# Row copies per slot, a second embedding buffer, a reordered opening and dense rows padded to 128 in a DLRM tower

**Profile.** One profiled execution on the slowest core, in us unless ns is written; L12 is line 12 of the kernel. 1 busy time (PEld: TensorE's weight loads), 2 busy tenths in 40 slices (PEclk: granted clock), 3 DMA queues, 4 the chain that ended last, 5 costly groups with the idle time before them and its releaser, 6 DMA issues.

```text
span 2872.0 us, 26506 instructions
## 1 busy us (share of the span) xinstructions
PE 2460.0 (86%) x8848; PEld 1625.8 (57%) x8848; DVE 2329.7 (81%) x1747; ACT 1432.3 (50%) x1689; POOL 2051.8 (71%) x1812
## 2 busy tenths in 40 slices
PE   0496898979889797996989899798997979899898
PEld 0254565646556565664656556465664656566565
DVE  1396797978889787996888799787987988799896
ACT  0153454645445454553545455454554545455454
POOL 6286777777777777876777787777877777785555
PEclk9798999999999999998999999999999999999998
DMA  3777677778858778787778868778787877878771
GB/s 99 201 179 185 152 193 192 184 194 195 211 151 204 192 183 207 179 209 169 176 202 195 214 160 205 193 180 207 183 207 180 193 196 184 211 177 213 186 173 37
DMA packets 120822, 527.94 MB, mean 184 GB/s; under 512 B 21390, under 2 KB 47134, under 8 KB 80289
## 3 DMA queue, kind: packets, MB, share of 16 engines
q1 hardware_dynamic: 100164, 520.12, 71.8%
q0 software_dynamic: 19968, 5.15, 2.7%
q10 hardware_dynamic: 552, 0.97, 0.1%
HBM read 518.29 MB, written 57.68 MB: 201 GB/s over the span
## 4 chain that ended last, share of the span: by engine, by line
PE 43%; POOL 20%; DMA 15%; DVE 12%; issue 8%; ACT 1%; SPq 1%; POOLq 0%; DVEq 0%; ACTq 0%
PE z L665 15%; DMA xs<-copies 15%; POOL low L381 11%; PE z L681 10%; PE z L674 8%; PE z L675 8%; DVE prod L570 7%; POOL emb L368 6%; DVE low L586 3%; DVE pp L578 2%; POOL total L391 1%; ACT high L502 1%; PE side L642 1%; PE side L640 1%; PE side L646 1%
## 5 line engine op out<-in xcount | busy, mean ns | idle before, releaser
L381 POOL TENSOR_TENSOR low<-prod,high 128x512 fp32r<-128x512 f32 x1024 | 1296.7, 1290 | 626.2 <-ACT high L502 552.1
L502 ACT ACTIVATE high<-prod 128x1024 fp32r<-128x1024 f32 x512 | 542.0, 1059 | 583.5 <-DVE prod L570 564.5
L506 ACT ACTIVATE high<-pp 128x1024 fp32r<-128x1024 f32 x512 | 525.7, 1027 | 502.1 <-DVE pp L578 499.3
L368 POOL DMA_INDIRECT emb<-in_tbl,ids_sb x624 | 594.8, 953 | 167.0 <-issue 130.7
L570 DVE TENSOR_TENSOR prod<-xs,y 128x1536 f32<-128x1536 f32 x256 | 447.6, 1748 | 242.9 <-DMA xs<-copies 236.5
L586 DVE TENSOR_TENSOR low<-pp,high 128x1024 fp32r<-128x1024 f32 x512 | 623.2, 1217 | 2.2 <-ACT high L506 2.2
L570 DVE TENSOR_TENSOR prod<-xa,y 128x1536 f32<-128x1536 f32 x256 | 447.8, 1749 | 115.9 <-PE z L665 88.1
L674 PE MATMUL z<-high,w1h 128*128 128x512 f32 x1024 | 521.3, 509 | 0.0
L674 PE MATMUL z<-high,w2h 128*128 128x512 f32 x1024 | 510.7, 499 | 0.0
L681 PE MATMUL z<-low,w1h 128*128 128x512 f32 x1024 | 299.0, 409 | 225.4 <-DVE low L586 201.0
L665 PE MATMUL z<-prod,w0f 128*128 128x512 f32 x896 | 401.1, 596 | 24.0 <-DVE prod L570 24.0
(11 more groups left out here) (44 smaller groups left out, 1907.8 us busy)
## 6 DMA issues: line engine op xcount, KB each, us to landing
xa<-copies SPq DMA_DIRECT2D x128, 1280.0 KB, 21.9
xs<-copies SPq DMA_DIRECT2D x128, 1280.0 KB, 11.1
x_rot<-rows_dram SPq DMA_DIRECT2D x63, 1638.0 KB
copies<-scratch SPq DMA_DIRECT2D x128, 320.0 KB
x_rep<-rows_dram SPq DMA_DIRECT2D x63, 234.0 KB
emb<-in_tbl,ids_sb POOLq DMA_INDIRECT x624
rows_dram<-scratch SPq DMA_DIRECT2D x16, 480.0 KB
scratch<-x_t SPq DMA_DIRECT2D x16, 256.0 KB, 7.9
```

The costliest lines, as they stand in the source:

```text
L368: nc.gpsimd.indirect_dma_start(emb[:, f * D:(f + 1) * D], None, tables[f], bass.IndirectOffsetOnAxis(ids_sb[:, n % 2, f:f + 1], 0)).then_i ...
L381: ins = nc.gpsimd.tensor_tensor(low[:, k % RING_L, i], prod[:, k % RING_S, nf + i], high[:, k % RING_H, i].bitcast(FP32), ALU.subtract)
L502: nc.scalar.activation(high[:, k % RING_H, 0:np_], prod[:, k % RING_S, nf:nf + np_], ACT.Copy).then_inc(high_p, 1)
L506: nc.scalar.activation(high[:, k % RING_H, np_:np_ + nd], pp[:, 0:nd], ACT.Copy).then_inc(high_d, 1)
```

**Old kernel.**

- median of 3 runs: 2884.89 us (2881.56 to 2885.55)
- the profiled execution's own time: 2873.82 us
- span of the profile: 2872.0 us
- TensorE matmul busy: 2460.0 us (86%)
- VectorE busy: 2329.7 us (81%)
- GpSimd busy: 2051.8 us (71%)
- ScalarE busy: 1432.3 us (50%)
- DMA moved: 527.94 MB, mean 184 GB/s

**Reference program.**

```python
e = stack([tbl_f[ids[:, f]] for f in range(39)], axis=1)     # (2048, 39, 16)
x0 = xk = e
for idx, (W, b) in enumerate([(w0, b0), (w1, b1), (w2, b2)]):
    z = relu(einsum('bhd,bkd,hks->bsd', x0, xk, W) + b[None, :, None])   # s = 128
    if idx != 2:
        xk, out = z[:, :64], z[:, 64:]
    else:
        out = z
    direct.append(out)
logit = sum(concatenate(direct, axis=1), axis=-1)            # (2048, 256)
h = concatenate([logit, dense_ctx], axis=1)                  # dense_ctx: (2048, 16)
h = relu(h @ W_top1 + b_top1)
h = relu(h @ W_top2 + b_top2)
y = h @ W_top3
```

**Change tried.** The copies of a block's rows, four in a row before, are issued one per slot, two slots ahead of their use, behind the loads of `x`. `emb` gets two buffers with a semaphore each, so that look-ups of a block need not wait for the transposes of the block before; they are spread over all four slots by a table of look-ups per step, and 24 of the second block's go ahead of the first step. In the opening the SyncE queue loads the first row tiles alone (ScalarE's queue loaded part of them before), with one semaphore for each of the three chunks; all four parts of `x` of slot 0 come ahead of the ordered rows and of the second copy. The dense rows and their weights are padded from 16 to 128 rows with zeros.

```diff
 def x_steps(n):
-    first = 4 * STEPS * n - 2 * STEPS
-    return (first + 7, first + 10) if n == 1 else (first - 3, first)
+    return 4 * STEPS * n - 2 * STEPS - 3, 4 * STEPS * n - 2 * STEPS
...
+LOOKUPS_IN_STEP = (1, 2, 1, 0, 1, 1, 1, 1, 1, 1, 0)
+EARLY = 24
 def lookup_steps(n):
-    begin, end = x_steps(n - 1)[1] + 4 if n > 1 else 2, x_steps(n)[0] - 4
-    return [begin + f * (end - begin) // F0 for f in range(F0)]
+    if n == 1:
+        return [max(f - EARLY, 0) for f in range(F0)]
+    begin, end = x_steps(n - 1)[0] - 4, x_steps(n)[0] - 4
+    return [t for t in range(begin, end) for _ in range(LOOKUPS_IN_STEP[t % STEPS])][:F0]
...
-        emb = sb("emb", [128, F0 * D])
+        emb = sb("emb", [128, 2, F0 * D])
-        wt1d_sb = sb("wt1d_sb", [DENSE, U1])
-        dense_sb = sb("dense_sb", [DENSE, 128])
+        wt1d_sb = sb("wt1d_sb", [128, U1])
+        dense_sb = sb("dense_sb", [128, 128])
...
             load_rep(0)
-            first_rot(sp, range(T0 // 2))
+            for i in range(3):
+                load_first_rot(i)
             copy_rows(0, 0)
+            for c in range(4):
+                load_x(0, c)
             order_rows(0)
-            for c in range(2):
-                load_x(0, c)
-            for q in range(1, DQ):
-                copy_rows(0, q)
+            copy_rows(0, 1)
             for g in range(SLOTS):
-                if g == 3:
-                    order_rows(1)
-                    for q in range(DQ):
-                        copy_rows(1, q)
                 if g % 4 == 3:
                     load_dense(g // 4)
                 if g + 1 < SLOTS:
                     load_rep(g + 1)
                     load_rot(g + 1)
-                if g % 4 == 2 and 2 < g and g + 2 < SLOTS:
+                if g % 4 == 2 and g + 2 < SLOTS:
                     n = (g + 2) // 4
                     x_to_scratch(n)
                     if n + 2 < BT:
                         load_ids(n + 2)
-                load_x(g, 2)
-                load_x(g, 3)
+                if g > 0:
+                    load_x(g, 2)
+                    load_x(g, 3)
                 if g + 1 < SLOTS:
                     if g == 0:
                         sp.wait_ge(low_weights, 3)
                     load_x(g + 1, 0)
                     load_x(g + 1, 1)
-                if g % 4 == 2 and g + 2 < SLOTS:
-                    n = (g + 2) // 4
-                    if n == 1:
-                        x_to_scratch(1)
-                        load_ids(3)
-                    else:
+                if g + 2 < SLOTS:
+                    n, q = (g + 2) // 4, (g + 2) % 4
+                    if q == 0:
                         order_rows(n)
-                        for q in range(DQ):
-                            copy_rows(n, q)
+                    copy_rows(n, q)
...
             for f in range(F0):
                 lookup(0, f)
+            pool.wait_ge(ids_in[1], 16)
+            for f in range(EARLY):
+                lookup(1, f)
...
-                        pool.wait_ge(side_ready, side_count("x", n - 1, 1))
+                        pool.wait_ge(side_ready, side_count("x", n - 2, 1))
...
-                    if t % STEPS == 0:
-                        dve.wait_ge(rot_in, (g + T0) * 16)
-                        dve.wait_ge(x0_ready, g + 1)
+                    if g == 0:
+                        dve.wait_ge(first_rot_in[t], 16 * nf)
+                    elif t % STEPS == 0:
+                        dve.wait_ge(rot_in, g * 16)
+                    dve.wait_ge(x0_ready, g + 1)
...
+            nc.vector.memset(wt1d_sb[:], 0.0)
+            nc.vector.memset(dense_sb[:], 0.0)
```

More of the change, by code:

```diff
@@ L117, in side_count @@
     return next(place for place, *rest in SIDE_OF.values() if rest == [kind, n, i])
+LOOKUPS_IN_STEP = (1, 2, 1, 0, 1, 1, 1, 1, 1, 1, 0)
+EARLY = 24
 def lookup_steps(n):
-    begin, end = x_steps(n - 1)[1] + 4 if n > 1 else 2, x_steps(n)[0] - 4
-    return [begin + f * (end - begin) // F0 for f in range(F0)]
+    if n == 1:
+        return [max(f - EARLY, 0) for f in range(F0)]
+    begin, end = x_steps(n - 1)[0] - 4, x_steps(n)[0] - 4
+    return [t for t in range(begin, end) for _ in range(LOOKUPS_IN_STEP[t % STEPS])][:F0]
+assert all(len(lookup_steps(n)) == F0 for n in range(1, BT))
 LOOKUPS = {}
@@ L127 @@
     for _f, _t in enumerate(lookup_steps(_n)):
-        LOOKUPS.setdefault(_t, []).append((_n, _f))
+        if _n > 1 or _f >= EARLY:
+            LOOKUPS.setdefault(_t, []).append((_n, _f))
 def build(nc, ids, tables, dense_t, w0a, w0b, w1, w2, biases, wt1, wt1d, wt2, wt3, bt1, bt2,
@@ L196, in build @@
         ids_in = [sem(f"ids_in{b}") for b in range(2)]
-        gathered = sem("gathered")
+        gathered = [sem(f"gathered{b}") for b in range(2)]
         ident_in = sem("ident_in")
@@ L207, in build @@
         rep_in = sem("rep_in")
+        first_rot_in = [sem(f"first_rot_in{i}") for i in range(3)]
         rot_in = sem("rot_in")
@@ L229, in build @@
         block = ctx.enter_context(nc.Block())
[L231 to L238, removed]
         def x_tiles(g, c):
@@ L277, in load_rep, with load_first_rot @@
                 sp.dma_start(x_rep[0:3 * F0], rows.unsqueeze(1).to_broadcast([F0, 3, C])).then_inc(rep_in, 16)
+            def load_first_rot(i):
+                _, first, nf, _, _ = CHUNKS[i]
+                rows = scratch[0]
+                for t in range(first, first + nf):
+                    windows = bass.AP(tensor=rows.tensor, offset=rows.offset + t * D * 128,
+                                      ap=[[D * 128, F0], [T0 * D * 128, 3], [1, C]])
+                    sp.dma_start(x_rot[0:3 * F0, t], windows).then_inc(first_rot_in[i], 16)
             def load_rot(g):
@@ L305, in load_dense @@
                     sp.wait_ge(side_read, side_count("top", n - 1, 1))
-                sp.dma_start(dense_sb[:], dense_t[:, n * 128:(n + 1) * 128]).then_inc(dense_in, 16)
+                sp.dma_start(dense_sb[0:DENSE], dense_t[:, n * 128:(n + 1) * 128]).then_inc(dense_in, 16)
             load_ids(0)
@@ L314, in _ @@
                 sp.dma_start(stage[n], w).then_inc(weights_in, 16)
-            for dst, src in [(bias[:], biases), (wt1_sb[:], wt1), (wt1d_sb[:], wt1d), (wt2_sb[:], wt2),
+            for dst, src in [(bias[:], biases), (wt1_sb[:], wt1), (wt2_sb[:], wt2),
                              (wt3_sb[:], wt3), (bt1_sb[:], bt1), (bt2_sb[:], bt2)]:
@@ L319, in _ @@
             sp.wait_ge(pads, 1)
+            sp.dma_start(wt1d_sb[0:DENSE], wt1d).then_inc(weights_in, 16)
             x_to_scratch(0)
@@ L368, in lookup @@
                 nc.gpsimd.indirect_dma_start(
-                    emb[:, f * D:(f + 1) * D], None, tables[f],
-                    bass.IndirectOffsetOnAxis(ids_sb[:, n % 2, f:f + 1], 0)).then_inc(gathered, 16)
+                    emb[:, n % 2, f * D:(f + 1) * D], None, tables[f],
+                    bass.IndirectOffsetOnAxis(ids_sb[:, n % 2, f:f + 1], 0)).then_inc(gathered[n % 2], 16)
             def low_part(t):
@@ L519, in _ @@
             x_side(0, 1, 2)
-            first_rot(act, range(T0 // 2, T0))
             copy_x0(0)
@@ L623, in x_side @@
                 if i == 0:
-                    pe.wait_ge(gathered, (n + 1) * 16 * F0)
+                    pe.wait_ge(gathered[n % 2], (n // 2 + 1) * 16 * F0)
                 for b in range(X_BLOCKS - 1) if i == 0 else [X_BLOCKS - 1]:
@@ L627, in x_side @@
                     col = b * 128 if i == 0 else 0
-                    ins = nc.tensor.transpose(side[0:rows, col:col + 128], emb[:, b * 128:b * 128 + rows], ident[:])
+                    ins = nc.tensor.transpose(side[0:rows, col:col + 128], emb[:, n % 2, b * 128:b * 128 + rows], ident[:])
                 ins.then_inc(side_ready, 1)
```

**Outcome.** Faster: a run takes 11.6% less time than it did.

The changed kernel takes 2550.05 us (median of 4 runs, 2548.85 to 2551.06) beside 2883.22 us of the kernel before in the same comparison: a ratio of 0.8845, 95% interval 0.8829 to 0.886. That is 333 us less, where 2605 us (2560 to 2680) was forecast. The profiled execution spans 2549.0 us.

The account below looks back on a forecast made before the run. The prediction took VectorE's multiplications, stalled waiting for xs, to set the pace. From 2884.9 us it took 267 us for 62 slots and 10 us for the opening, giving 2608 us, stated as 2605 us, range 2560 to 2680 us.

Parts of the forecast that it names:

- The main cause: VectorE's multiplications wait 236.5 us in 34 places for xs; in one slot of four, four row copies are queued ahead.
- The strongest case against a gain: Each slot's copy makes xs late, spreading the same 15 us per block over four slots: about 2885 us; same time given 0.02.
- gaps: DMA queue in the slots: DMA is busy 0.74 to 0.86, so one copy per slot should fit into the idle rest.
- The look-ups: On GpSimd, spread from roughly three slots to all four: busy 32.1 us a slot on average, below VectorE's pace.
- The step that failed most: Padded dense rows, put at zero together with the memsets.
- GpSimd's 24.04 us: GpSimd's busy time in the slot with few look-ups, beside about 36 us where they crowd.
- The other term that was mis-sized: Slots between the opening and the last: 38.4 us each instead of 42.7 us, 62 x 4.3 = 267 us gained.
- a base of 42.68 us per slot: Slot length before the change, from four successive slots: 170.71/4, given as 42.7 us.
- the sum of 2608 us: Whole kernel: 2884.9 us less 267 us for the slots and 10 us for the opening; stated as 2605 us.
- The opening: Loading xs ahead of later copies starts the second slot at an estimated 124 us instead of 134.30 us: 10 us gained.

**Why the forecast was right about the direction and short on the size.**

The forecast was 2605 us, with a range from 2560 to 2680 us; the kernel takes 2550 us, from 2883 us. The forecast was summed from 62 slots (a slot is a quarter of the work on a block of 128 samples) of 38.4 us instead of 42.7 us, from 10 us in the opening, and from nothing for the padded dense rows.

**The main cause was named rightly: row copies that stand ahead of the loads of `xs`, the row tiles with a single buffer, in one queue.** With the four copies of a block put back in one row, and nothing else, the kernel took 2760.6 us, 211 of the 333 us, and VectorE waited 211.0 us for xs instead of 8.8 us. In one such slot xs landed 26.0 us after its issue instead of some 10.2 us, and one slot in four took 51.8 us instead of 37.54 us. The profile before showed this already: 236.5 us of waiting for xs, at a mean DMA share of 0.74 to 0.86 per slot. A mean share under one says little here, where a buffer can only be refilled late; the row of copies was in front at that moment. The Trainium skill, "DMA: Bandwidth & Descriptors", section "Queues, rings and completion order", says that on each DMA engine a queue's descriptors are consumed in ring order; the traces agree, with those 26.0 us beside 10.2 us.

**The strongest case against a gain, that one copy a slot would make xs late each time, did not come about.** Waits for xs are 8.8 us in 8 places after the change. But with two copies in every second slot the kernel took 2693.4 us, 143 us more: 4.8 us for each of the 30 extra copies, where the 45 extra copies of four in a row cost 4.7 us each. One copy a slot fits, and each further one is paid for; the forecast's word "gaps" was too generous, and so was the idea, held before that run, that 3.6 us would be absorbed. How much room the one copy leaves was not measured.

**The look-ups were rightly counted in.** Spread over all four slots they were forecast to leave GpSimd busy 32.1 us a slot, below VectorE's pace, and GpSimd is now busy 31.0 to 33.5 us. With the look-ups alone crowded into three slots of four again the kernel took 2612.2 us, 62 us more, with TensorE waiting 97.4 us for GpSimd instead of 16.5 us.

**The step that failed most: the padding of the dense rows from 16 to 128 was put at zero, without a reason.** Without it, and all else as changed, the kernel took 2579.8 us, 30 us more (25 us by the spans of the profiles). The profile before did carry the sign: the small matmuls on the 16 dense rows had a median of 372 ns beside 275 ns for those on 128 rows. The duration of one matmul understates it, as it and the two behind it start late: the distances from start to start lose 0.4 us for each of the 64 small ones, some 25 us. And in the stretch of a slot's length in which they stood, TensorE was busy 39.79 of 39.79 us, so that whatever is taken from it comes off the time. The forecast read that stretch for GpSimd's 24.04 us alone and took VectorE to set the pace in every slot.

**The other term that was mis-sized is the slot.** 38.4 us was forecast, 37.84 us is the mean, which is 35 us over 62 slots. 24 of these are the padding again (38.22 us a slot without it); the other 11 us lie in the 38.4 us itself, for which the forecast gave no working. Ten more us come from a base of 42.68 us per slot, taken from a single block where the mean over all was 42.84 us. And 12 us come from adding a difference of spans to a median: the median before lies 12.9 us above its profiled span, the one after 1.1 us. That is 24 + 11 + 10 + 12 = 57 of the 58 us from the sum of 2608 us to the 2550 us measured; the rest is in the opening, the tail and rounding.

**The opening held.** 10 us were forecast, limited by the row load behind the x tiles. The second slot began 11.0 us earlier, after a wait of 11.17 us for that row load, and with the opening of before alone the kernel took 2558.3 us, 8 us more (13 us by the ratio to the kernel before in that comparison).

The parts do not add up exactly. Three of them undone together (copies, look-ups, padding) cost 270 us where the single runs sum to 303; the slot with the wait for xs and the one behind it lose nothing to crowded look-ups there, which fits GpSimd making up its lag while VectorE stands for xs. The remaining 55 us to the kernel before (2875.8 us in the same comparison) are, by the traces, the opening, the second block's rows that came late, and three slots lengthened by 7 to 11 us. In each of these three a look-up was held at its issue for 5.5 to 9.7 us; what held it is not settled, and the single embedding buffer was not put back alone.

**What to carry to other kernels.**

Look for the transfer with the least freedom (here a single buffer that can be refilled only some 12 us before its next use) and count what program order puts ahead of it in its queue at that time; spreading the background copies one per period gained 211 us here without a byte saved. Where one engine is busy for the whole of a slot, read that slot's instructions one by one, by their distance from start to start and not only by their duration. A wait that goes away can expose the lags that were made up during it: here three parts undone together cost 270 us, and one by one 303 us.

**What was not expected of the hardware.**

A matmul on 16 rows between matmuls on 128 rows costs more than one padded to 128, for 128 columns in float32: 0.32 us to its start, 0.41 us from there to the next start and 0.33 us to the one after, where 128 rows throughout give 0.22 us each. It is not the change of the row count alone: each of these matmuls is two passes, and the second pass on 16 rows, too, starts 0.21 us after the first, where 128 rows give 0.11 us. The weight load is no longer (181 to 184 ns beside 186 to 192 ns in the same stretch), but it starts late, first without and then with the padding (start us, us; two passes a row):

```profile
1049.17 0.29 PEld L650 LDWEIGHTS side<-dense_sb,wt1d_sb 16*128 16x128 f32 x2
1042.61 0.30 PEld L652 LDWEIGHTS side<-dense_sb,wt1d_sb 128*128 128x128 f32 x2
```

The matmul on 16 rows starts at 1049.17 us, together with its load; the padded one at 1042.72 us, 0.11 us behind its load, which ran beside the matmul before. The Trainium skill, "TensorE: Matmul & The Clock Gate", section "Step-by-step: what each phase is for", says that the row count does not matter for the time of a weight load; the load's duration agrees within 6%. What cost 0.4 us a time here is when the load could start. Why it started late is not shown.

Each extra copy of 640 KB from DRAM to DRAM cost 4.7 to 4.8 us on the path of xs, although the DMA engines were busy only 0.83 to 0.91 of a slot in the changed kernel. The idle part lies ahead of the xs loads, which are issued only when their buffer is free: in one slot the DMA share is 0.46 in the 3.65 us before their issue and 0.94 in the 20.1 us from it on, in the next 0.10 in the 4.2 us before and 0.94 in the 19.8 us from it on. Why an extra copy is not taken up by this idle time is not shown.
